# Attention, projection and the MLP's convolution in one block, with the convolution's first taps and bands made during the projection

**Profile.** The page is one execution under the profiler, slowest core; times in us unless marked ns, Lnnn a source line. Parts: engine busy times, 40 slices in busy tenths (PEclk is TensorE's granted clock), DMA queues, the critical chain, the costliest instruction groups (busy, mean ns, idle before and its releaser), DMA issues. The chain is left out here.

```text
span 1378.4 us, 23449 instructions; the slowest of 8 cores (1368.7 to 1378.4 us)
## 1 busy us (share of the span) xinstructions
PE 1308.6 (95%) x7832; PEld 1256.2 (91%) x7832; DVE 1052.8 (76%) x2020; ACT 998.8 (72%) x1503; POOL 493.3 (36%) x496
## 2 busy tenths in 40 slices
PE   7989997999999999999999999999977896999988
PEld 7989996999999999999999999999977896899888
DVE  8866666888888888888888888888764895455455
ACT  8755552888888888888888888888841894555422
POOL 0013232555555555555555555555640000000000
PEclk8998997899999999999999999999989898899999
DMA  6526865500500502303105005000046773011011
GB/s 176 142 73 215 284 237 171 105 6 6 108 6 6 108 6 38 78 6 80 34 6 108 8 5 109 5 6 6 5 125 192 193 192 82 20 33 35 1 35 52
DMA packets 114066, 106.85 MB, mean 78 GB/s; under 512 B 50042, under 2 KB 105572, under 8 KB 111932
## 3 DMA queue, kind: packets, MB, share of 16 engines
q1 hardware_dynamic: 113948, 105.36, 29.5%
HBM read 65.45 MB, written 37.16 MB: 74 GB/s over the span
## 5 line engine op out<-in xcount | busy, mean ns | idle before, releaser
L1118 POOL TENSOR_TENSOR a_e_lo<-a_e_full,a_e_hi 128x384 fp32r<-128x384 f32 x432 | 445.6, 1032 | 342.9 <-ACT a_e_hi L1130 340.1
L1202 DVE TENSOR_REDUCE a_mx_part<-a_ps_m 128x2 f32<-128x768 f32 x423 | 404.9, 957 | 102.9 <-PE a_ps_m L1305 93.0
L1152 ACT ACTIVATE a_e_full<-a_ps_s 128x768 f32<-128x768 f32 x432 | 350.5, 811 | 84.6 <-PE a_ps_s L1325 80.2
L1130 ACT ACTIVATE a_e_hi<-a_e_full 128x768 fp32r<-128x768 f32 x427 | 358.1, 839 | 1.5 <-issue 1.5
L1188 DVE TENSOR_TENSOR a_e_lo<-a_e_full,a_e_hi 128x384 fp32r<-128x384 f32 x432 | 253.3, 587 | 3.8 <-ACT a_e_hi L1130 3.8
L1339 PE MATMUL a_ps_o<-a_e_hi,a_v 128*97 128x384 f32 x864 | 228.6, 346 | 2.0 <-DVE a_e_lo L1188 2.0
L1339 PE MATMUL a_ps_o<-a_e_lo,a_v 128*97 128x384 f32 x864 | 220.9, 337 | 0.0
L1339 PEld LDWEIGHTS a_ps_o<-a_e_lo,a_v 128*97 128x97 f32 x864 | 140.3, 162 | 10.8
L1325 PE MATMUL a_ps_s<-h_q,h_k_hi 97*128 97x384 f32 x432 | 148.0, 343 | 1.8 <-DVE a_mx_part L1202 1.7
L1325 PE MATMUL a_ps_s<-h_q,h_k_lo 97*128 97x384 f32 x432 | 147.2, 341 | 0.0
L1325 PE MATMUL a_ps_s<-a_q,w_hi 97*128 97x384 f32 x432 | 146.0, 338 | 0.8 <-DMA a_q<-a_mx_row 0.8
(11 more groups left out here) (165 smaller groups left out, 2077.7 us busy)
## 6 DMA issues: line engine op xcount, KB each, us to landing
v<-n_v SPq DMA_DIRECT2D x6, 1152.0 KB, 8.1
a_v<-v SPq DMA_DIRECT2D x8, 864.0 KB, 16.5
local<-c_res SPq DMA_DIRECT2D x20, 315.0 KB
c_tap_raw<-in_taps SPq DMA_DIRECT2D x20, 265.8 KB
n_xc<-in_x SPq DMA_DIRECT2D x6, 576.0 KB, 5.2
n_lc<-local SPq DMA_DIRECT2D x6, 576.0 KB, 6.2
k_hi<-n_k_hi SPq DMA_DIRECT2D x6, 576.0 KB, 3.3
k_lo<-n_k_lo SPq DMA_DIRECT2D x6, 576.0 KB, 4.6
```

Source lines behind the costliest of these rows:

```text
L1118: pool.tensor_tensor(e_lo[:, e, 1], e_full[:, e, 1], f32(e_hi[:, e, 1]), ALU.subtract).then_inc(lo_pool, 1)
L1130: act.activation(e_hi[:, slot(par, n)], e_full[:, slot(par, n)], ACT.Copy).then_inc(e_hi_made, 1)
L1152: act.activation(e_full[:, slot(par, n)], ps_s[:, n % 2, :, 0:CHUNK], ACT.Exp, scale=float(HD) ** -0.5).then_inc(e_made, 1)
L1202: dve.tensor_reduce(mx_part[:, par, t, 2 * pair:2 * pair + 2], max_bank(h, u), AX.X, ALU.max).then_inc(mx_red[u % 2], 1)
```

**Old kernel.**

| | before |
|---|---|
| median of 3 runs | 1380.99 us |
| the profiled execution | 1380.18 us |
| its span on the slowest core | 1378.4 us |
| spans of the 8 cores | 1368.7 to 1378.4 us |
| PE busy | 1308.6 us (95%) |
| VectorE (DVE) busy | 1052.8 us (76%) |
| ScalarE (ACT) busy | 998.8 us (72%) |
| GpSimd (POOL) busy | 493.3 us (36%) |

**Task.**

```python
# block 0, x: (4, 384, 48, 48)
local = depthwise_conv7x7(x, conv_w); local = batch_norm(local)
qkv = layernorm(x) @ qkv_w.T + qkv_b;  q = q + layernorm(local)
out = softmax(q @ k.T * 48 ** -0.5) @ v          # 8 heads of 48, 2304 tokens
y = x + out @ proj_w.T + proj_b
# block 1
z = depthwise_conv7x7(y, dw_w) + dw_b
z = layernorm(z) @ w1 + b1;  z = gelu(z)         # 1536 channels
gx = sqrt(sum over tokens of z ** 2);  nx = gx / (mean(gx) + 1e-6)
out = y + (grn_g * (z * nx) + grn_b + z) @ w2 + b2
```

**Change tried.** Attention, projection and second convolution become one block; the convolution's engine programs are functions that are called from it. Memory in SBUF is placed by hand in three slabs so that the tiles of all of them fit together, and `yt` (the tile that `y` is stored from) moves to a buffer of the q/k/v stage. The convolution's accumulators are the same 8 PSUM banks that attention uses, beginning with bank 5.

During the projection the taps of batches 0, 1 and 2 are loaded, split and, for batches 0 and 1, widened: GpSimd takes units 0 to 3 of batch 0 and 0, 1 of batch 1, ScalarE 4 to 6 and 5, 6, VectorE 2 to 4 of batch 1. The last two chunks of the projection are interleaved by tile, and their stores are split by tile. The first x is loaded once tile 0 of all chunks has landed. The first convolution's block does the work of before.

```diff
+    ORDER = [(s, m) for s in range(S - 2) for m in range(CT)] + [(S - 2, 0), (S - 2, 1), (S - 1, 0), (S - 2, 2), (S - 1, 1), (S - 1, 2)]
...
@@ sync
-            for s in range(S):
+            sp.wait_ge(o_done, NHEAD * STEPS)
+            for s in range(S - 2):
                 if s + HELD < S:
                     load_heads(s + HELD)
...
                 if s + HELD < S:
                     load_res(s + HELD)
-            sp.wait_ge(stored, NHEAD * NCH * 16)
-            sp.wait_ge(y_stored, S * 16)
+                if s < 3:
+                    conv.load_taps(sp, s)
+                else:
+                    conv.load_affine(sp)
...
+            store_y(S * CT - 4, S - 2, slice(0, 2), top_stored)
+            store_y(S * CT - 3, S - 1, slice(0, 1), top_stored)
+            store_y(S * CT - 2, S - 2, slice(2, 3), y_stored)
+            sp.wait_ge(y_stored, (S - 2) * 16)
+            sp.wait_ge(top_stored, 32)
+            for cut in conv.first_cuts:
+                conv.load_x(sp, 0, [cut])
+            store_y(S * CT - 1, S - 1, slice(1, 2), y_stored)
+            conv.load_x(sp, 1, None)
+            store_y(S * CT, S - 1, slice(2, 3), y_stored)
+            conv.load_x(sp, 2, None)
+            sp.wait_ge(y_stored, (S + 1) * 16)
+            conv.sync(sp)
@@ gpsimd
+            pool.wait_ge(o_done, NHEAD * STEPS)
+            conv.raw_edges(pool)
+            conv.zero_edges(pool)
+            for n, units in enumerate(conv.early_pool):
+                if n == 1:
+                    pool.wait_ge(stored, NHEAD * NCH * 16)
+                conv.taps_low(pool, n)
+                for c in units:
+                    conv.widen_pool(pool, n, c)
@@ scalar, in the loop over s, and behind it
+                if s == S - 4:
+                    act.wait_ge(o_done, NHEAD * STEPS)
+                    conv.taps_high(act, 0)
+                if s == S - 3:
+                    conv.taps_high(act, 1)
+                if s == S - 2:
+                    conv.widen_act(act, 0, conv.both, conv.early_act[0][0])
+            for c in conv.early_act[0][1:]:
+                conv.widen_act(act, 0, conv.both, c)
+            conv.taps_high(act, 2)
+            act.wait_ge(stored, NHEAD * NCH * 16)
+            for c in conv.early_act[1]:
+                conv.widen_act(act, 1, conv.both, c)
+            for i in range(len(conv.first_cuts)):
+                conv.x_high_first(act, i)
+            conv.x_high(act, 1)
+            conv.x_high(act, 2)
+            conv.scalar(act)
@@ vector
+            p_low(0)
+            for i, (s, m) in enumerate(ORDER):
+                if m == 0:
+                    if i < (S - 1) * CT - 2:
+                        p_low(s + 1)
...
+                if i in (S * CT - 3, S * CT - 2):
+                    dve.wait_ge(stored, NHEAD * NCH * 16)
+                    conv.widen_dve(dve, 1, conv.both, conv.early_dve[1][i - S * CT + 3])
+            for i in range(len(conv.first_cuts)):
+                conv.x_low_first(dve, i)
+            conv.widen_dve(dve, 1, conv.both, conv.early_dve[1][2])
+            conv.x_low(dve, 1)
+            dve.wait_ge(conv.tap_lo_made, 2)
+            conv.taps_low(dve, 2)
+            conv.x_low(dve, 2)
+            conv.vector(dve)
@@ tensor
             for s in range(1, S):
                 project_turn(s)
-                project(s - 1)
-            project(S - 1)
+                for i in range((s - 1) * CT, s * CT):
+                    project(i)
+            for i in range((S - 1) * CT, S * CT):
+                project(i)
+            pe.wait_ge(y_made, S * CT - 2)
+            conv.tensor(pe, range(1))
+            pe.wait_ge(y_made, S * CT)
+            conv.tensor(pe, range(1, conv.batches))
@@ called from there
+    def widen_pool(pool, n, c):
+        pool.wait_ge(tap_lo_made, taps_made(n))
+        by = of_channel[0:CP, c:c + 1].unsqueeze(2).to_broadcast([CP, 2 * BG * OE, PS])
+        pool.tensor_tensor(wide(n, BOTH, c), narrow(n, BOTH), by, ALU.mult).then_inc(wide_pool, 1)
```

More of the change, by code:

```diff
@@ L1 @@
 from contextlib import ExitStack
+from dataclasses import dataclass
 from itertools import product
@@ L40 @@
 OE = OB * EB
+FAR = 96000
 TAPS = OE * PS
@@ L181, in conv_stage @@
     assert len(beside.cuts) + FIRST_BESIDE < BATCHES and BG == len(ACT_AFTER) and BATCHES * BG == PG and 0 < SPARE < PC
[L183 to L307, removed]
@@ new lines, in conv_programs @@
+    tmp = sb("tmp", [P, 3, PG])
+    eps_bn = sb("eps_bn", [P, 1])
+    res, stored = results.res, results.sems
+    x_in = [sem(f"x_in{k}") for k in range(RAW)]
+    tap_in = [sem(f"tap_in{k}") for k in range(RAW)]
+    tap_first, x_first = sem("tap_first"), sem("x_first")
+    edges = sem("edges")
+    par_in, zeroed, eps_made, bn_sd, bn_dve = sem("par_in"), sem("zeroed"), sem("eps_made"), sem("bn_sd"), sem("bn_dve")
+    tap_hi_made, tap_lo_made, x_hi_made, x_lo_made = sem("tap_hi_made"), sem("tap_lo_made"), sem("x_hi_made"), sem("x_lo_made")
@@ new lines, in dst_of, with x_loads, bank, taps_made @@
+    def dst_of(n, j0, j1, skip):
+        at = group_start(n * BG + j0) + skip
+        return dst[0, at:at + (j1 - j0) * PC - skip].rearrange("(g c) (s r) -> (c s) g r", c=PC - skip, r=RUN)
+    def x_loads(n):
+        return 16 * SIDES * sum(len(pieces(m)) for m in range(n % RAW, n + 1, RAW))
+    def bank(g):
+        return (g + 5) % BANKS
+    def taps_made(n):
+        return n + (1 if early else len(FIRST_CUTS))
+    def x_made(n):
+        return n + len(FIRST_CUTS)
+    taps_v = taps.rearrange("p (n g) t -> n p g t", g=BG)
@@ new lines, in wide_first, with narrow_first, widened @@
+    def wide_first(part, c, cut):
+        return band[0:CP, 0, part, cut[0] * OE:cut[1] * OE, c, :]
+    def narrow_first(part, cut):
+        return tap_split[0:CP, 0, part, cut[0]:cut[1]].rearrange("p g (o s) -> p (g o) s", s=PS)
+    def widened(eng, n):
+        if early and n >= 0:
+            later = max(n - 1, 0)
+            eng.wait_ge(wide_act, sum(len(units) for units in EARLY_ACT[0:n + 1]) + later * len(ON_ACT))
+            eng.wait_ge(wide_pool, sum(len(units) for units in EARLY_POOL[0:n + 1]))
+            if n:
+                eng.wait_ge(wide_dve, sum(len(units) for units in EARLY_DVE) + later * len(ON_DVE))
+        elif n >= 0:
+            for done, first_units, second, units in ((wide_act, FIRST_ACT, SECOND_ACT, ON_ACT), (wide_dve, FIRST_DVE, SECOND_DVE, ON_DVE)):
+                eng.wait_ge(done, len(first_units) * 2 * len(FIRST_CUTS) + (n >= 1) * len(second) + max(n - 1, 0) * len(units))
@@ new lines, in widened_first, with load_taps, load_x @@
+    def widened_first(eng, i, part):
+        eng.wait_ge(wide_act, len(FIRST_ACT) * (2 * i + part + 1))
+        eng.wait_ge(wide_dve, len(FIRST_DVE) * (2 * i + part + 1))
+    def load_taps(sp, n):
+        sp.dma_start(tap_raw[0:CP, n % RAW], taps_v[n]).then_inc(tap_in[n % RAW], 16)
+    def load_x(sp, n, cuts):
+        sp.wait_ge(edges, n + 1)
+        for side in range(SIDES):
+            for j0, j1 in cuts or pieces(n):
+                sp.dma_start(x_raw[side * SP_ROWS:(side + 1) * SP_ROWS, n % RAW, j0:j1, side:side + RB].rearrange(
+                    "p g r w -> p g (r w)"), src_of(n, side, j0, j1)).then_inc(x_in[n % RAW], 16)
@@ new lines, in load_affine, with sync, load, store @@
+    def load_affine(sp):
+        sp.dma_start(par[0:CP], affine).then_inc(par_in, 16)
+    def sync(sp):
+        def load(n):
+            k = n % RAW
+            if n >= RAW:
+                sp.wait_ge(tap_lo_made, taps_made(n - RAW))
+            a0 = FIRST_CUTS[0][1] if n == 0 else 0
+            sp.dma_start(tap_raw[0:CP, k, a0:BG], taps_v[n][:, a0:BG]).then_inc(tap_in[k], 16)
+            if n < RAW:
+                sp.wait_ge(edges, n + 1)
+            if n >= RAW:
+                sp.wait_ge(x_lo_made, x_made(n - RAW))
+            for side in range(SIDES):
+                for j0, j1 in pieces(n):
+                    sp.dma_start(x_raw[side * SP_ROWS:(side + 1) * SP_ROWS, k, j0:j1, side:side + RB].rearrange(
+                        "p g r w -> p g (r w)"), src_of(n, side, j0, j1)).then_inc(x_in[k], 16)
+        def store(n):
+            cuts = pieces(n) if n == BATCHES - 1 else [(0, BG)]
+            for j0, j1 in cuts:
+                sp.wait_ge(res_made, n * BG + j1)
+                skip = SPARE if len(cuts) > 1 and j1 == BG else 0
+                sp.dma_start(dst_of(n, j0, j1, skip), res[skip * PS:CP, n % 2, j0:j1]).then_inc(stored[n % 2], 16)
+                results.counts[n % 2] += 16
+        if not early:
@@ L315, in _ @@
             load(0)
[L316 to L327, removed]
@@ new lines, in sync @@
+            load_affine(sp)
+        for n in range(RAW if early else 1, BATCHES + 5):
+            if n < BATCHES:
+                load(n)
+            if n == BATCHES and first is not None:
+                into, source, arrived = first
+                sp.dma_start(into, source).then_inc(arrived, 16)
+            if n >= 5:
```

(199 more changed lines are left out.)

417 lines of the change are left out of this document (196 added, 221 removed).

**Effect.** Change in run time: -0.4%.

The kernel after takes 1374.77 us (median of 5 runs, 1374.38 to 1376.71) against 1380.99 us before: a ratio of 0.996, with a 95% interval of 0.9947 to 0.9973. That is a gain of 6.2 us, clear of the noise, and 0.3 us from the forecast. Now and then one die runs slower as a whole, whatever the kernel, and the times, ratios and median spans given here leave such executions out.

What follows compares the result with a forecast made beforehand. PE was taken as the limit on both sides of the seam between projection and second convolution, but idle 8.59 us across it. Gains of 4.7 + 3.3 us less 1.5 us gave net 6.5 us: 1374.5 us, range 1370.5 to 1378.5.

Steps and rivals of the forecast that it cites:

- The path over y sets the start: Between projection and second convolution: first store about 4.7 us earlier, 7.9 us kept from made tile to first matmul.
- The bands leave the path: Start of the second convolution: taps and bands of the first two batches leave the path, and band waits should vanish.
- The estimate for GpSimd: GpSimd inside the projection: 2.9 us for each 1080-element band, four in batch 0, some 13 us within 40.
- The projection pays for the tap loads: Projection: three tap loads queue with heads from memory, already awaited for 1.76 us; 1.5 us taken off the gain.
- The start-up of the convolution: Second convolution's first groups: 6.3 us lost to half clock and late bands; half clock keeps about 3, 3.3 gained.
- The sum: Whole kernel: 4.7 + 3.3 = 8.0 us gained, 1.5 us taken off, net 6.5 us.
- The way to a slower end: Projection: tap loads and ScalarE's in-order waits stall several chunks by 10 us in all, ending near 1384 us; slower 0.05.

**Why the prediction was right.**

The forecast was 1374.5 us, and 1374.77 was measured, against 1380.99 before. The main cause is the earlier start of the second convolution: PE's idle time between projection and convolution fell from a median of 9.0 to 3.6 us, mostly because the first x is loaded as soon as tile 0 of all chunks has landed, and no longer behind all of y and a barrier. With that load alone put back behind the last store, the gap was 7.85 us, and the time from the end of attention to the end of the convolution 136.2 us, against 131.8 with the change and 137.5 before it.

- **The path over y sets the start: right.** The prediction took the first store three tiles of 1.56 us earlier, 4.7 us, and kept 7.9 us from that tile to the first matmul. Measured: 7.8 us on the slowest core and a median of 7.5 (7.0 to 8.3) over all. The 7.9 came from one core of the kernel before, where the median is 8.3; so the gap shrank by 5.4 us, 4.6 for the three tiles and 0.8 for the path behind them, which the prediction had kept. With the tiles of the last two chunks in plain order, so that the awaited one is made one tile later, the gap grew by 1.4 us.
- **The bands leave the path: right.** On all 8 cores the first convolution matmul now waits for the split of x, not for a band. With their making moved behind the last y, the gap was 6.6 us on every core and ended with a band, and the convolution ended 2.2 us later. The estimate for GpSimd was too high: a band of 1080 elements took 1.96 us and not 2.9.
- **The projection pays for the tap loads: right, and slightly undersized.** 1.5 us were taken off for tap loads that queue with the projection's own; 1.9 were measured. In the trace it shows as ScalarE waiting in order for the taps (7.35 us on the slowest core), with the next chunk's work behind it. With ScalarE's split of the taps put one chunk later, PE no longer waited for that work, but for heads from memory (up to 1.95 us); only 0.4 us came back. With all work on taps moved behind the last y and the loads left where they were, again only 0.4 came back; either is within scatter. With tap loads of 53 instead of 266 KB and the rest filled with a constant, the projection ended 1.6 us earlier, though ScalarE still waited 4.5 to 6.8 us for the first of them. So it is the size of the loads in busy DMA queues (share 0.87 to 1.06 from 1035 to 1055 us on the slowest core), as the prediction had it. The Trainium skill ("DMA: Bandwidth & Descriptors", Queues, rings and completion order) says that descriptors are consumed in ring order on each DMA engine. That agrees with the first tap load, issued behind a store and a residual of 576 KB each: 7.7 us passed from its issue to its first use, and 4.8 to 7.1 us even when it had only 53 KB.
- **The start-up of the convolution: the direction right, its parts mis-sized.** The convolution took 6.3 us more than the 80.5 that its 55 groups take at the pace of the later ones, and 3.3 of them were to come back; 2.05 did. The pauses at the start of batches 1 and 2 are gone (a median of 1.6 us). They weren't all waits for bands: on four cores the pause at batch 1 ended with the low part of x, which VectorE had made behind its bands. The pause at batch 2 is gone in part because PE is slow ahead of it: with PE kept busy in the gap and the clock at 1.00, it was there on all 8 cores, 0.4 to 2.1 us, and ended with a band. The half-clock stretch went only from 8.8 to 7.8 us. Work takes twice as long at half clock, so that stretch still costs half its length, 3.9 us, not the 3 that were left in the sum. 80.5 and 3.9 make 84.4; 84.30 was measured.
- **The sum.** The start gained 3.7 us (forecast 4.7 - 1.5 = 3.2), the convolution 2.05 (forecast 3.3). Two misses of 0.5 and 1.25 us with opposite signs give 5.8 us, where 6.5 were forecast. A hit to 0.3 us is closer than the terms deserve, and that is luck; the mechanism isn't.
- **The way to a slower end didn't come about.** Stalls of 10 us in all were feared, with an end near 1384 us; ScalarE's waits for taps were real, two of 4.0 to 7.9 us on every core, but PE had the rest of a chunk to work on and lost at most 1.7 us at a time to them.

What would have gone wrong with one step more: had the prediction taken the half clock away as well, it would have been about 3 us too low. With 20 matmuls whose result nobody reads in the gap, the convolution ran its first two batches at full clock on all 8 cores, but its median length stayed at 84.5 us. Batches 0 and 1 were done sooner, batch 2's bands weren't, PE paused up to 2.1 us there, and on five cores its clock fell to 0.50 at that point instead. Only on three cores, where those pauses were under 1 us, did it take 81.1 to 81.8.

**What to carry to other kernels.**

Where one stage reads back from memory what the last one stored, look for the part of the store that the first step needs, make that part first, and store it by itself. Here the convolution ended 4.4 us later without that, and 2.2 us later when the operands weren't prepared ahead. Price what is moved into a stage by that stage's DMA queues too, even if its engines have time: the early tap loads cost 1.6 us of those 2.2. No run took both the early loads and the early work away, so what the early taps bring net stays open. A wait in the trace isn't yet the cause of a delay: taking ScalarE's away brought 0.4 us. A start at half clock can hide the next late operand, so look at what is ready when, before buying the clock back.

**What the runs showed of the hardware.**

- PE's granted clock fell to 0.50 behind gaps of 3.4 to 4.4 us on all 8 cores of the kernel after, and came back after anything from 3.4 to 11.7 us of half clock under unbroken matmuls. With the gap filled, it stayed at 1.00, and then fell on five cores behind shorter pauses of 1.4 to 2.1 us in a dense stretch. The length of the pause alone doesn't decide it: in the kernel before, one of 0.98 us was followed by 10.2 us of half clock on one core, and one of 1.53 us on another by none. The Trainium skill ("TensorE: Matmul & The Clock Gate", Part 1) says that the throttled state is the default and activity releases it; the return to 1.00 under matmuls agrees.
- GpSimd needed 1.96 us for 1080 elements with one operand broadcast from a column (1.8 ns each), but 1.35 us for 540 with two full operands (2.5 ns each), and 1.03 for 384 (2.7 ns). The Trainium skill ("GPSIMD Engine Reference", Instruction dispatch) says that its two read streams share one SBUF port. The higher cost with two full operands fits that, but no run here separates it from other causes.
- VectorE's sums of the projection, with one operand from PSUM, took 0.62 us before and after, also while GpSimd made bands. Its subtractions with two SBUF operands during attention (128x384) took 0.55 us when GpSimd was idle, and 0.94 to 1.38 us in the four on each core that had a GpSimd subtraction beside them from start to end. The Trainium skill ("GPSIMD Engine Reference", Specifications) says that GpSimd shares its SBUF interfaces with VectorE, with contention when VectorE has two SBUF inputs; both figures agree.
